# Second attention: another order of scores, values and projections within a pair of heads, and a zero product in bf16

### Which function is being tuned?

```python
x = x + attn_a(layernorm(x))   # 16 heads of 8 channels
x = x + ffn(layernorm(x))
x = x + attn_b(layernorm(x))   # the second attention, below
x = x + ffn(layernorm(x))

QKV = inputs @ Wqkv_w.T + Wqkv_b               # 3 x 16 heads x 64
scores = einsum('bhqd,bhkd->bhqk', Q, K) / math.sqrt(64) + causal mask
z = exp(scores - max(scores))
S = z / (sum(z) + ghost[head])
A = einsum('bhqk,bhkd->bhqd', S, V)
out = A @ Wo_w.T + Wo_b
```

### What does the change do?

The blocks of a step are taken in the order 512, 128, 384, 256 (before: 512, 384, 256, 128). TensorE makes two of them, then the values' product of three pairs before, then the other two, then everything else, and last the projection of Q and K, now for the pair after the next. VectorE and ScalarE follow: `low` and `high` stand at the end of their steps. `project_pair(1)` fills the gap that two pairs ahead leaves at the start. The product with zeros that opens an output bank, once in each batch, reads its zeros as bf16 instead of float32.

```diff
@@ -615,7 +615,7 @@
         at = 2 * CAUSAL + (2 + n % 3) * QUADS * RUN
         return flat[:, at:at + QUADS * RUN].rearrange("p (g r) -> p g r", g=QUADS)
 
-    TILE_OF = (3, 2, 1, 0)
+    TILE_OF = (3, 0, 2, 1)
 
     def tile_of(i):
         return TILE_OF[i]
@@ -972,7 +972,8 @@
                 pe.wait_ge(c.o_normal, n + 1)
                 if p == 0:
                     wait(pe, c.b_added, b)
-                    pe.matmul(ps[:, 4, :], c.causal_mask[0:SQ, 0:P], c.causal_mask[0:SQ, :], start=True, stop=False)
+                    zeros = c.causal_mask[0:SQ, 0:S - P].bitcast(BF16)
+                    pe.matmul(ps[:, 4, :], zeros[:, 0:P], zeros[:, 0:S], start=True, stop=False)
                 for t in range(TILES):
                     tok = slice(t * P, (t + 1) * P)
                     mm = pe.matmul(ps[:, 4, tok], out_at(n)[:, tok], c.wob[:, p, :],
@@ -982,23 +983,28 @@
             def all_values(n):
                 times_values_b(n, range(TILES))
 
-            def project_next(n):
+            def project_pair(n):
+
+                project_b(n, 0, 7, c.qb_ps)
+                project_b(n, 1, 5, c.kb_ps)
+
+            def project_ahead(n):
 
                 b, p = divmod(n, PAIRS)
-                wait(pe, c.vb_sb, values_before(n))
-                if p == PAIRS - 1:
+                m = mix[2 + b]
+                pe.wait_ge(c.vb_sb, values_before(n + 1))
+                pe.wait_ge(c.qb_lo, n + 2)
+                pe.wait_ge(c.kb_lo, n + 2)
+                if p == 3:
+                    pe.wait_ge(c.xt_ok, m.k + 1)
+                if p == 5:
+                    pe.wait_ge(c.k_relu, m.k + 1)
+                if p == 6:
                     pe.wait_ge(c.xn_lo_ok, B + b + 2)
-                project_b(n + 1, 0, 7, c.qb_ps)
-                m = mix[2 + (n - 1) // PAIRS]
-                if p == 4:
-                    pe.wait_ge(c.xt_ok, m.k + 1)
-                if p == 6:
-                    pe.wait_ge(c.k_relu, m.k + 1)
+                    pe.wait_ge(c.r_tanh, m.k + 1)
                 if p == 7:
-                    pe.wait_ge(c.r_tanh, m.k + 1)
-                if p == 0 and n > 0:
                     pe.wait_ge(c.gated_ok, m.k + 1)
-                project_b(n + 1, 1, 5, c.kb_ps)
+                project_pair(n + 2)
 
             def last_steps():
                 s = STEPS
@@ -1051,18 +1057,16 @@
                 m = mix[2 + b]
 
                 scores(n, 0)
+                scores(n, 1)
                 if n == 0:
                     pe.wait_ge(c.oa_sb, STEPS)
-                if n + 1 < ALL:
-                    project_next(n)
-
-                scores(n, 1)
-                if n == 0:
                     turn_batch(B - 1)
+                    project_pair(1)
                 if n >= 3:
                     all_values(n - 3)
 
                 scores(n, 2)
+                scores(n, 3)
                 if p in VALUE_STEPS:
                     for v in (0, 1):
                         project_values_b(n, values_before(n) + v)
@@ -1082,13 +1086,14 @@
                     if b == B - 1:
                         mix[6].turn_input(pe, 7)
 
-                scores(n, 3)
                 if n >= 4:
                     output_product_b(n - 4)
                 if n >= 3:
                     turn_reciprocals(n - 3)
                 if n == 0:
                     output_product(B - 1)
+                if n + 2 < ALL:
+                    project_ahead(n)
 
             pe.wait_ge(c.ident_loaded, 16)
             keep_clock_with_identity(10)
@@ -1358,29 +1363,25 @@
                 maxima_b(n, 0)
                 if n == 0:
                     divide_last_group()
+                maxima_b(n, 1)
                 if n >= 1:
+                    turn_squares(n - 1, 2)
                     turn_squares(n - 1, 3)
-
-                maxima_b(n, 1)
-                if n + 1 < ALL:
-                    low(n + 1, 0, c.qb_hi, c.qb_lo)
-                    low(n + 1, 1, c.kb_hi, c.kb_lo, 5)
-                if n < ALL - 1:
-                    turn_squares(n, 0)
+                if n == 0:
+                    low(1, 0, c.qb_hi, c.qb_lo)
+                    low(1, 1, c.kb_hi, c.kb_lo, 5)
                 if p == 4 and b > 0:
                     add_output_b(b - 1)
 
                 maxima_b(n, 2)
-                if n < ALL - 1:
-                    turn_squares(n, 1)
+                maxima_b(n, 3)
                 if p == 7:
                     m.gate(dve, 5)
                 if p == 6 and b + 1 < B:
                     input_low_b(b + 1)
-
-                maxima_b(n, 3)
                 if n < ALL - 1:
-                    turn_squares(n, 2)
+                    turn_squares(n, 0)
+                    turn_squares(n, 1)
                 if n == 0:
                     add_output(B - 1)
                 if p == 3:
@@ -1393,6 +1394,9 @@
                     mix[3 + b].statistics(dve)
                 if p == 7 and b + 1 < B:
                     m.add(dve)
+                if n + 2 < ALL:
+                    low(n + 2, 0, c.qb_hi, c.qb_lo)
+                    low(n + 2, 1, c.kb_hi, c.kb_lo, 5)
 
             raw_0, raw_a = raw_weights(c)
             dve.wait_ge(c.ident_loaded, 16)
@@ -1631,27 +1635,28 @@
                 b, p = divmod(n, PAIRS)
                 m = mix[2 + b]
 
-                if n + 1 < ALL:
-                    high(n + 1, 0, c.qb_ps, c.qb_hi)
-                    high(n + 1, 1, c.kb_ps, c.kb_hi, 5)
                 exponentials_b(n, 0)
                 exponentials_b(n, 1)
                 if n == 0:
                     keep_turned(B - 1)
+                    high(1, 0, c.qb_ps, c.qb_hi)
+                    high(1, 1, c.kb_ps, c.kb_hi, 5)
+                if n >= 3:
+                    keep_output_b(n - 3)
                 if n >= 1:
                     exchange(act, n - 1, 3, (0, 1))
-                if n >= 3:
-                    keep_output_b(n - 3)
+
                 exponentials_b(n, 2)
+                if p == 6 and b + 1 < B:
+                    input_high_b(b + 1)
                 if n >= 1:
                     exchange(act, n - 1, 3, (2, 3))
+                exponentials_b(n, 3)
                 if p == 3:
                     m.keep_input(act, 5)
                 if p == 5:
                     m.rectify(act, 5)
                 if p == 6:
-                    if b + 1 < B:
-                        input_high_b(b + 1)
                     m.receive(act, 5)
                 if p == 7 and b == B - 1:
                     mix[6].keep_input(act, 7)
@@ -1660,7 +1665,9 @@
                         keep_values_b(values_before(n) + v)
                 if n >= 3:
                     keep_reciprocals(n - 3)
-                exponentials_b(n, 3)
+                if n + 2 < ALL:
+                    high(n + 2, 0, c.qb_ps, c.qb_hi)
+                    high(n + 2, 1, c.kb_ps, c.kb_hi, 5)
                 if p == 5:
                     m.square(act)
```

### What did one profiled run look like?

The page is one execution under the profiler, slowest core; times in us unless marked ns, Lnnn a source line. Parts: engine busy times, 40 slices in busy tenths (PEclk is TensorE's granted clock), DMA queues, the critical chain, the costliest instruction groups (busy, mean ns, idle before and its releaser), DMA issues.

```text
span 575.0 us, 11503 instructions
## 1 busy us (share of the span) xinstructions
PE 537.9 (94%) x3551; PEld 308.6 (54%) x3551; DVE 480.7 (84%) x1195; ACT 409.9 (71%) x1025; POOL 333.3 (58%) x347
## 2 busy tenths in 40 slices
PE   7999998999999999878999999999999999999895
PEld 6543433443443434455557666666665666665673
DVE  4978898899889885498999889989889897899754
ACT  3038788878978777577787878687877787868612
POOL 6144769428522674145685667983769864757600
PEclk9969999999999999998999999999999999999999
DMA  5663220511411000037767677767776767686811
GB/s 151 221 206 98 87 65 9 184 38 36 145 51 64 1 2 1 0 82 172 202 156 192 168 196 165 187 164 203 168 191 162 199 165 197 165 216 155 211 29 36
DMA packets 39932, 73.92 MB, mean 129 GB/s; under 512 B 10048, under 2 KB 16576, under 8 KB 39744
## 3 DMA queue, kind: packets, MB, share of 16 engines
q1 hardware_dynamic: 33344, 59.91, 40.1%
q10 hardware_dynamic: 6528, 13.28, 8.6%
HBM read 12.47 MB, written 7.86 MB: 35 GB/s over the span
## 4 chain that ended last, share of the span: by engine, by line
PE 38%; issue 4%; DVE 4%; ACT 3%; ACTq 1%; POOL 1%; POOLq 0%; DVEq 0%
PE ps L911 10%; PE ps L952 9%; PE ps L978 4%; PE ps L346 4%; PE ps L348 3%; PE ps L347 3%; PE ps L932 2%; ACT probs L1560 2%; DVE stack L1255 1%; PE ps L408 1%; DVE ps L1268 1%; ACTq L636 1%; PE ps L975 1%; PE ps L339 1%; DVE probs L1279 1%
## 5 line engine op out<-in xcount | busy, mean ns | idle before, releaser
L1175 DVE TENSOR_REDUCE neg_max<-ps 128x1 f32<-128x512 f32 x256 | 161.4, 684 | 20.8 <-PE ps L767 19.6
L1490 ACT ACTIVATE probs<-ps 128x512 f32<-128x512 f32 x256 | 138.9, 609 | 37.8 <-PE ps L774 37.5
L1560 ACT ACTIVATE probs<-ps,neg_max_b 128x512 f32<-128x512 f32 (+3 forms) x256 | 132.2, 533 | 30.7 <-DVE neg_max_b L1268 30.4
L1268 DVE CUSTOM_DVE_ANT_0 ps<-ps,causal_mask 128x512 f32<-128x512 f32 (+3 forms) x256 | 118.6, 505 | 28.1 <-PE ps L911 27.5
L1279 DVE STREAM_TRANSPOSE probs<-probs 128x1024 f32<-128x1024 f32 (+1 forms) x124 | 104.1, 839 | 0.0
L911 PE MATMUL ps<-stack 64*128 64x512 f32 (+3 forms) x768 | 94.0, 350 | 5.9 <-ACT probs L1560 5.9
L767 PE MATMUL ps<-stack,q_stack 32*128 32x512 f32 x256 | 79.0, 507 | 9.5 <-DVE neg_max L1175 8.6
L774 PE MATMUL ps<-q_stack,stack 32*128 32x512 f32 x256 | 81.5, 502 | 1.3 <-DVE xn_lo L1211 1.3
L911 PEld LDWEIGHTS ps<-stack 64*128 64x128 f32 x768 | 57.5, 186 | 40.9 <-issue 29.8
L767 PEld LDWEIGHTS ps<-stack,q_stack 32*128 32x128 f32 x256 | 31.3, 185 | 81.9 <-DVE neg_max L1175 57.0
L797 PE MATMUL ps<-probs,v_a 128*32 128x512 f32 x512 | 69.1, 611 | 4.1 <-ACT probs L1490 3.0
(11 more groups left out here) (180 smaller groups left out, 928.5 us busy)
## 6 DMA issues: line engine op xcount, KB each, us to landing
probs<-probs SPq DMA_DIRECT2D x252, 104.0 KB, 2.6
q_stack<-probs SPq DMA_DIRECT2D x120, 104.0 KB, 2.6
probs<-probs ACTq DMA_DIRECT2D x84, 104.0 KB, 2.7
q_stack<-probs ACTq DMA_DIRECT2D x40, 104.0 KB, 2.8
stack<-rows_k SPq DMA_DIRECT2D x15, 256.0 KB, 2.7
q_stack<-rows_q SPq DMA_DIRECT2D x15, 256.0 KB, 3.0
rows_k<-stack SPq DMA_DIRECT2D x13, 256.0 KB, 3.0
rows_q<-stack SPq DMA_DIRECT2D x12, 256.0 KB, 3.2
```

The lines of the kernel that those rows point to most:

```text
L1175: dve.tensor_reduce(c.neg_max[:, s % 2, j + a, qt:qt + 1], ps[:, n_bank(("N", s, i, a)), :], AX_X, ALU.max, negate=True).then_inc(c.n_free, 1)
L1268: dve.tensor_tensor_reduce(out=s, in0=s, in1=c.causal_mask[:, S - w:S], scale=-1.0, scalar=FLOAT_MAX, op0=ALU.add, op1=ALU.min, accum_out= ...
L1490: act.activation(probs(j + a, kt), ps[:, t_bank(("T", n, a)), :], ACT.Exp, scale=SCALE_A)\
L1560: act.activation(p_rows(t)[:, a, :], ps[:, 2 * (i % 2) + a, 0:w], ACT.Exp, scale=-1.0, bias=c.neg_max_b[:, h, t:t + 1], accum_out=c.sum_b[ ...
```

### How fast was the old version?

| what | before |
|---|---|
| time, median of 3 runs | 580.96 us (580.88 to 581.25) |
| the profiled execution's own time | 576.78 us |
| its span | 575.0 us |
| TensorE matmul (PE) busy | 537.9 us, 94% |
| VectorE (DVE) busy | 480.7 us, 84% |
| ScalarE (ACT) busy | 409.9 us, 71% |
| GpSimd (POOL) busy | 333.3 us, 58% |
| PE, DVE, ACT busy from 310 to 350 us | 40.00, 34.49, 31.70 us |
| PE, DVE, ACT busy from 350 to 390 us | 39.81, 37.62, 30.92 us |
| PE, DVE, ACT busy from 390 to 430 us | 40.00, 34.50, 30.93 us |
| PE, DVE, ACT busy from 430 to 470 us | 39.96, 37.76, 31.36 us |

### What was predicted before the run?

TensorE was taken to set the pace, with new waits on VectorE and ScalarE lengthening each pair: 31 pairs by 0.95 us, less 2.5, gives 27 us, so 608 us, 8 times in 10 between 586 and 632; slower: 0.79.

### Faster or slower?

The edit cost 9.2% of the run time.

The kernel became slower: 639.51 us median of 4 runs (631.88 to 643.12) against 580.92 us, a ratio of 1.092 with a 95% interval of 1.084 to 1.100. The ratio, as every ratio here, leaves out executions more than 1.5% longer than the kernel's fastest, after the change two of four, at granted clocks of 0.941 and 0.938 (the others: 0.969 and 0.961); without them the median is 634.56 us, 53.6 us above before. The profiled execution took 631.88 us.

The account below looks back on a forecast made before the run.

Parts of the forecast that it names:

- low parts in front of the first maximum: Start of a pair on VectorE: first maximum starts about 1.65 us after its scores began, where before it was 1.0.
- a second burst at some 4.1 us: Reused score bank: the second burst can start some 4.1 us into the pair, TensorE being ready after about 3.5.
- Up to 11.4 us: Pair with values: the chain through ScalarE's exponentials, transfer issues and bank emptying makes it last up to 11.4 us.
- The floor of 9.9 us: Each pair: second burst at 4.1 us, then some 5.1 us of TensorE work; at least 9.9 us, 0.25 more.
- the second wait: Projection waits for the values' banks, emptied by ScalarE (1.09 us) after the last exponentials and transfer issues (0.81 us).
- the average: Mean time of a pair over the 31 pairs, taken as 10.6 us, a loss of 0.95 us each.
- the zero product's saving: Product with zeros, 4.5 us in four batches: in bf16 2 to 3 us of it go, 2.5 subtracted.
- a starting point of some 9.65 us: Pair before the change, to which the forecast added 0.95 us for its 10.6; its cited pair takes 9.68 us.
- The other side: If the waits hide, TensorE's work sums to about 9.2 us per pair and the kernel ends at some 564 us.

### Why the direction was right and the size wrong

**The main cause.** Q and K for the pair after the next are projected at the end of a step, into the two banks that also take the step's new values and feed-forward products, and ScalarE empties those banks only behind four blocks of exponentials and four transfer issues. TensorE waits 48.5 us for that ahead of the projection, where before the change it waited 0.6 us; with 14.8 us ahead of scores (before: 5.9) this makes up the 56.6 us that the 31 steps lost. With the projection and its high and low parts put back between the two bursts (the first two blocks of scores and the last two), one pair ahead, and the rest of the change kept, the kernel took 582.4 us beside 580.5 for the kernel before, a ratio of 1.000 (0.995 to 1.004); with the whole change the ratio is 1.092. The other way round, with the projection and those parts at the end as the only thing moved, it is 1.039 (1.034 to 1.045). So the projection's place is needed for the loss, and the new order, which alone costs nothing that can be measured, makes its price larger. Both runs move the high and low parts along with the projection; that its wait is for ScalarE is shown by the traces and by the two runs below, in which ScalarE's list alone is rearranged or shortened.

The chain of waits shows how it runs. One step of the kernel after (start, length, engine and line; ACTq is ScalarE issuing transfers, line 1564 the exponentials, 1582 the copy of the output, 1592 the emptying of the banks, 346 the projection, 911 the scores):

```profile
470.62 0.88 ACT probs L1564 x5
471.51 0.49 ACT a_chan L1582
472.00 0.36 ACTq L636
...
472.39 0.87 ACTq L636
...
473.52 0.51 ACTq L636
474.03 0.47 ACT probs L1564
...
475.17 0.51 ACT probs L1564 x2
...
475.71 1.09 ACT v_b L1592 x2
...
476.85 0.50 PE ps L346
...
478.51 1.18 PE ps L911 x12
```

From 470.62 to 476.85 us not one TensorE instruction is on the chain: it runs through ScalarE's exponentials, its copy of the output, issues of transfers, two more blocks of exponentials and the copy of the values. With the banks emptied before the last exponentials the kernel fell from 639.5 to 612.8 us; with no transfers issued by ScalarE (a quarter of the exchanged data is not sent then), to 609.0. Both take a piece out of this chain.

**What was right.** The forecast was slower, for these reasons: low parts in front of the first maximum, which was to start 1.65 us into its step (measured 1.50), a second burst at some 4.1 us (measured 470.86 less 467.00, 3.86), and a projection that waits for ScalarE to empty the banks. "Up to 11.4 us" for a pair with values was measured as 11.44 us in the step from 467.00 to 478.44; at a granted clock of 1.00 only the first pair of a batch went clearly beyond it, with 12.28 us. The floor of 9.9 us for a pair without the second wait fits as well, though its terms weren't all written out: two maxima and two exponentials one after the other would give 4.4 and not 4.1 us (the second maximum runs beside the first exponential), and 4.1 and 5.1 leave 0.7 us unnamed, the burst itself. From the start of the second burst to the next scores, without the projection's wait, TensorE took 5.85 us (436.92 to 444.52, less 1.75), where the forecast had 5.8 (9.9 less 4.1).

**What was wrong: the average.** The forecast put the average step at 10.6 us, between the floor of 9.9 and the 11.4, and so 27 us in all; the steps averaged 11.33 us and lost 56.6 us, and the medians stand 58.6 us apart (639.51 less 580.92). Of the 29.6 us that the 27 fall short of 56.6, the average has 22.6 (31 by 0.73); 2.5 are the zero product's saving, and the remaining 4.5 come of a starting point of some 9.65 us a step, where the mean before is 9.50. The second wait was priced as one of the pairs with new values, four of eight. But three of the other four put feed-forward products into the same banks, and ScalarE's copies of those come at the same place. They take nearly as long: 11.04, 11.23 and 11.20 us from 455.96, 388.92 and 310.27 us on. Only the last pair of a batch has no copy by ScalarE to wait for, and there the step takes 8.93 us, less than the 9.41 us before. The rows show the wait and its absence (the projection is line 346, the product ahead of it line 932):

```profile
408.29 0.60 PE L932 MATMUL ps<-ident,a_tok 128*128 128x128 f32 x4
410.27 0.47 PE L346 MATMUL ps<-xn_hi,wb_hi 128*128 128x512 f32 x1 [1.39 <-ACT v_a L490]
...
418.85 0.60 PE L932 MATMUL ps<-ident,a_tok 128*128 128x128 f32 x4
419.20 0.47 PE L346 MATMUL ps<-xn_hi,wb_hi 128*128 128x512 f32 x1
```

At 410.27 the projection stands 1.39 us and longer behind a feed-forward copy (`v_a`); at 419.20 it follows at once. (Part of that gain is given back: the next step, the first of a batch, takes 12.28 us, before 9.67.)

**What was left out: the first three steps.** They take 37.0 us (239.02 to 276.03), before 27.3 (240.51 to 267.82): 9.7 of the 56.6 us that the steps lost. TensorE is idle for 10.9 us in them, before 6.2: there is no product with values yet to fill the time between the bursts, and the second and third steps wait 2.59 us each there (before, 1.39). The other 5.0 us are TensorE's own busy time, with one pair's projection more and a granted clock of 0.78 in this stretch, before 0.94; how they divide was not separated.

**What stays open.** The low parts in front of the first maximum were forecast to cost 0.25 us a step on their own. With them moved behind the first two maxima the kernel took 643.9 us: the first maximum came 0.50 us earlier, but the third came 0.80 us later. So that move doesn't help, and what their place costs alone isn't shown. The zero product takes 3.0 us less (4.5 less 1.5), and 2.5 were subtracted in full; on an engine that waits 63 us elsewhere it can't be read out of the time. The other side, 564 us if all waits hid, came in no run: with the projection back between the bursts TensorE was still idle for 19.9 of the 292.4 us of the 31 steps.

### What carries over to other kernels?

Before work of a full engine is moved to the end of a step, ask which buffer it needs and which engine gives that buffer back last; a projection two pairs ahead in its data can still be late for its bank. When a move closes a loop over several engines, sum the loop once with every in-order engine's list in it, transfer issues among them, and for every kind of step; the step time is the longest such sum, and an average between the floor and that sum is no forecast. An order that was free on its own (1.000) raised the price of another move from 1.039 to 1.092, so the halves are to be timed apart.

### What did the runs show of the hardware that was not expected?

**The granted clock fell where TensorE waited.** Before, the clock was 1.00 from 270 to 550 us (and at the lower level for some 3 us from 264.6 us on, in the third step); after, 0.92 from 270 to 310 us and 0.96 from 350 to 430, with TensorE busy for 30.9 of 40 us and for 32.4 and 34.7. Two stretches (PE, PEld, DVE, ACT and POOL busy with their counts, then the clock, and the DMA engines' share and GB/s), and the starts of projections of 512 columns before and after the fall:

```profile
484.00:487.89 3.89, 2.00 (x14) 1.47 (x13) 3.60 (x17) 2.88 (x10) 1.44 (x2) 1.00 0.91 220
487.89:490.31 2.42, 2.42 (x7) 1.46 (x7) 0.45 (x1) 1.03 (x2) 1.85 (x3) 0.60 1.00 219
```

```profile
477.65 0.39 PE L346 MATMUL ps<-xn_hi,wb_hi 128*128 128x512 f32 x1
477.88 0.39 PE L347 MATMUL ps<-xn_hi,wb_lo 128*128 128x512 f32 x1
...
488.90 0.63 PE L346 MATMUL ps<-xn_hi,wb_hi 128*128 128x512 f32 x1
489.32 0.63 PE L347 MATMUL ps<-xn_hi,wb_lo 128*128 128x512 f32 x1
```

TensorE was busy for half of the first stretch (2.00 of 3.89 us), and its clock fell in the next. It didn't fall each time: after a wait of 2.73 us, ahead of the projection at 308.71 us, it stayed at 1.00. The projections start 0.23 us apart at the higher level (2.4 GHz) and 0.42 us at the lower (1.2 GHz). The Trainium skill (TensorE: Matmul & The Clock Gate, section "Wait — 56ns, not 53.3ns?") gives 215.7 and 426.7 ns for 512 columns at the two levels; the trace agrees at the lower level and has some 15 ns more at the higher. The first steps of batches allow a comparison: 12.28 us from 420.78 at a clock of 1.00, 14.38 us from 510.64 at 0.91. Of the 2.10 us between them 1.10 are the projection itself, 1.60 us long at the higher level (431.46 to 433.06) and 2.70 us at the lower (522.32 to 525.02); the other 1.00 us are longer waits before the fall. So the clock added to the loss, but it isn't the main cause: the step from 467.00 to 478.44 takes its 11.44 us at a granted clock of 1.00.

**ScalarE's issue of a transfer is time of ScalarE.** Three of a step's four issues hold the chain above for 0.36, 0.87 and 0.51 us, and the next exponentials start behind them; with no such issues the third block's exponentials start 5.42 us into a step and not 6.36, with the maxima they need at the same time. The Trainium skill (DMA: Bandwidth & Descriptors, section "Rules for kernel authors") says that spreading transfers over the issuing engines brings no bandwidth and only saves sequencer issue time. The run without these issues (and without the data that they send, a quarter of the exchange), 609.0 us beside 639.5, shows what that time was worth here, where the issuing engine had become the critical one.
